# Own tokens' decayed sums in four levels of six products in all instead of three levels of seven, with a reordered opening

## The diff under test

The levels become four: 32 in parts of 16, 16 in parts of 8, 8 in parts of 2, 2 in parts of 1. Slots go from six (and the last level's one) to five (and one): the first two levels have one product each, the third three. There is one gating and one addition more, since each level has its own factor. On TensorE the levels 0 to 2 stand in a row ahead of the turn of unit 8. PSUM banks of the levels and the seam move accordingly. In the opening, the turn of batch 1 follows that of batch 0 directly and the warm-up products come behind both, 10 and 4 of them instead of 12 and 6; on ScalarE the deviation of batch 3 and both first taps of batch 0 come ahead of the copy of batch 2.

```diff
--- before.py
+++ after.py
@@ -36,9 +36,9 @@
 
-LEVELS = [(32, 8), (8, 2), (2, 1)]
+LEVELS = [(32, 16), (16, 8), (8, 2), (2, 1)]
 NL = len(LEVELS)
-SLOTS = [(lv, i) for lv in range(NL - 1) for i in range(1, 4)]
+SLOTS = [(lv, i) for lv in range(NL - 1) for i in range(1, LEVELS[lv][0] // LEVELS[lv][1])]
 NS = len(SLOTS)
 SLOTS_OF = [[s for s, (lv, _) in enumerate(SLOTS) if lv == level] for level in range(NL - 1)] + [[NS]]
 SEAM = NL
@@ -51,8 +51,8 @@
 UNITS_FIRST = [m for m, _ in UNITS[:FIRST]]
 
-WARM_LOAD = 6
-WARM_START, WARM_TURN_YZ, WARM_SCALE, WARM_ROUTE, WARM_HEADS = 12, 1, 4, 2, (2, 2)
+WARM_LOAD = 4
+WARM_START, WARM_TURN_YZ, WARM_SCALE, WARM_ROUTE, WARM_HEADS = 10, 1, 4, 2, (2, 2)
 
 PAIR_AT = [sum(B - d for d in range(lag)) for lag in range(B)]
@@ -223,8 +223,8 @@
 
         DT_BANK = 3
-        LEVEL_BANKS = (1, 5, 1)
-        SEAM_BANKS = (1, 2)
+        LEVEL_BANKS = (5, 1, 2, 1)
+        SEAM_BANKS = (1, 5)
         TOK_BANKS = (4, 0)
         YZT_BANKS = (6, 0)
         O1_BANKS, X1T_BANKS, UP_BANKS, RS_BANK, Y2_BANK, W_GAP_BANK = (3, 4), (0, 6), (1, 2), 3, 5, 3
@@ -411,7 +411,7 @@
                     mm = sums(s, 1, s * H)
                 mm.then_inc(ex_ps, 1)
                 for lv in range(NL + 1):
-                    mm = sums(NS + lv, 3, (B + lv) * H)
+                    mm = sums(NS + lv, 3, (B - 1 + lv) * H)
                 mm.then_inc(ex_ps, 1)
 
             def first_channels(n, b):
@@ -423,8 +423,8 @@
 
             pe.wait_ge(ident_ready, 1)
             transpose_h(0)
+            transpose_h(1)
             keep_warm(WARM_LOAD, FIRST_WARM_BANK)
-            transpose_h(1)
             pe.wait_ge(in_lead, 16)
             pe.wait_ge(hT_sb, 1)
             first_channels(0, 0)
@@ -472,12 +472,14 @@
             def level(lv):
 
                 pe.wait_ge(cbm_ready, 1)
-                if lv == 0:
+                if lv == NL - 1:
+                    pe.wait_ge(ex_sb, 2)
+                elif lv == 0:
+                    pe.wait_ge(z_sb, 1)
+                elif lv == 1:
                     pe.wait_ge(term_ready, 1)
-                if lv == 1:
-                    pe.wait_ge(z_sb, 1)
-                if lv == 2:
-                    pe.wait_ge(ex_sb, 2)
+                else:
+                    pe.wait_ge(past_taps[HALO], UNIT_BANKS.index(LEVEL_BANKS[lv]) + 6)
                 mine = SLOTS_OF[lv]
                 for s in mine:
                     pe.wait_ge(src_ready, s + 1) if s < NS else pe.wait_ge(xsd_ready, 1)
@@ -529,16 +531,17 @@
             past_products()
             past_channels(8)
             past_by_token(4)
-            level(2)
+            level(NL - 1)
             past_products_by_token()
             past_channels(9)
             past_by_token(6)
             past_by_token(7)
             level(0)
+            level(1)
+            level(2)
             past_by_token(8)
-            level(1)
             past_by_token(9)
-            pe.wait_ge(term_ready, 2)
+            pe.wait_ge(term_ready, NL - 1)
             pe.wait_ge(cb_past_sb, 1 + C)
             seam(0, 2)
             seam(2, 1)
@@ -705,11 +708,11 @@
             turned(0)
             deviation(2)
             turned(1)
+            deviation(3)
             act.wait_ge(in_lead, 16)
             first_tap_of_first(0, 0)
-            deviation(3)
+            first_tap_of_first(1, 0)
             turned(2)
-            first_tap_of_first(1, 0)
             turned_last()
             first_tap_of_first(0, 1)
             first_tap_of_first(1, 1)
@@ -745,7 +748,7 @@
             act.wait_ge(scanned, 2)
             act.activation(w_heads[:, :, 0:PAST], dta_from[:, :, 1:], ACT.Exp).then_inc(w_exp, 1)
             first_tap(3)
-            half = B * H
+            half = (B - 1) * H
             act.wait_ge(ex_ps, 1)
             act.activation(ex_slot[:, :, :], PS[:, 1, 0:NS * H].rearrange("p (i h) -> p i h", h=H), ACT.Exp)\
                .then_inc(ex_sb, 1)
@@ -958,8 +961,8 @@
                 .then_inc(own_sum, 1)
             pool.wait_ge(z_sb, 1)
             pool.wait_ge(ex_sb, 2)
-            gate(level_scale[:, 0, :], 0)
-            gate(level_scale[:, 1, :], 1)
+            for lv in range(NL - 1):
+                gate(level_scale[:, lv, :], lv)
             gate(seam_scale[:, :], SEAM)
             pool.wait_ge(norm_mean_ready, 1)
             pool.wait_ge(w_sum_ready, MZ)
@@ -971,14 +974,15 @@
             pool.tensor_tensor(own_term[:, :], own_term[:, :], terms[:, NL - 1, :], ALU.add).then_inc(own_sum, 1)
             pool.wait_ge(own_sum, 2)
             pool.tensor_tensor(y_own[:, :], own_term[:, :], z[:, :], ALU.mult).then_inc(own_sum, 1)
-            pool.wait_ge(own_sum, 3)
-            pool.wait_ge(term_ready, 2)
-            pool.tensor_tensor(y_own[:, :], y_own[:, :], terms[:, 0, :], ALU.add).then_inc(own_sum, 1)
-            pool.wait_ge(own_sum, 4)
-            pool.wait_ge(term_ready, 3)
+            for lv in range(NL - 2):
+                pool.wait_ge(own_sum, 3 + lv)
+                pool.wait_ge(term_ready, 2 + lv)
+                pool.tensor_tensor(y_own[:, :], y_own[:, :], terms[:, lv, :], ALU.add).then_inc(own_sum, 1)
+            pool.wait_ge(own_sum, NL + 1)
+            pool.wait_ge(term_ready, NL)
             for half in range(2):
                 mine = slice(half * HID // 2, (half + 1) * HID // 2)
-                pool.tensor_tensor(y_own[:, mine], y_own[:, mine], terms[:, 1, mine], ALU.add).then_inc(own_sum, 1)
+                pool.tensor_tensor(y_own[:, mine], y_own[:, mine], terms[:, NL - 2, mine], ALU.add).then_inc(own_sum, 1)
 
             pool.wait_ge(ms_ready, 1)
             pool.tensor_tensor(rms[:, :], ms[:, 0:1], mhalf[:, 0:1], ALU.pow).then_inc(rms_ready, 1)
@@ -1137,8 +1141,9 @@
             unit_tap(9, 2)
             unit_tap(9, 3)
             gated_level(0)
+            gated_level(1)
             weigh_past(8)
-            gated_level(1)
+            gated_level(2)
             weigh_past(9)
```

## The program it belongs to

```python
zxbcdt = x @ W_in.T                      # x is layer-normalised
xBC = _causal_conv_silu(xBC, conv_w)     # 4 taps, then SiLU
dt = jax.nn.softplus(dt_raw + dt_bias)
a = (dt * A)
cum = jnp.cumsum(a, axis=2)              # 64 heads
Lmat = jnp.exp(jnp.where(tril, diff, -jnp.inf))
CB = jnp.einsum('bcihn,bcjhn->bcijh', Cc, Bc)
M = CB * Lmat * dtc[:, :, None, :, :]
Yd = jnp.einsum('bcijh,bcjhp->bcihp', M, xs_c)
...
y = (Yd + Yoff) + D * xs
yz = y * (z * jax.nn.sigmoid(z))
yn = yz * jax.lax.rsqrt(jnp.mean(yz * yz, axis=-1, keepdims=True) + EPS) * norm_w
return yn @ W_out.T
```

## Baseline

| what | value |
|---|---|
| median of 3 runs | 78.7 us (78.56 to 78.98) |
| the profiled execution's own time | 78.63 us |
| its span on the slowest core (all: 76.2 to 76.9) | 76.9 us |
| TensorE busy | 70.6 us, 92% |
| VectorE busy | 53.3 us, 69% |
| ScalarE busy | 41.4 us, 54% |
| GpSimd busy | 31.1 us, 40% |
| chain that ended last | TensorE 70%, VectorE 14%, ScalarE 8%, issue 3%, GpSimd 1% |
| lead weights (`lead_sb`) | issued at 2.18 us, landed 6.2 us later |
| granted clock of TensorE | 1.00 in every stretch looked at |

### One profiled run, no edit

The page is one execution under the profiler, slowest core; times in us unless marked ns, Lnnn a source line. Parts: engine busy times, 40 slices in busy tenths (PEclk is TensorE's granted clock), DMA queues, the critical chain, the costliest instruction groups (busy, mean ns, idle before and its releaser), DMA issues.

```text
span 76.9 us, 1463 instructions; the slowest of 8 cores (76.2 to 76.9 us)
## 1 busy us (share of the span) xinstructions
PE 70.6 (92%) x520; PEld 53.1 (69%) x520; DVE 53.3 (69%) x143; ACT 41.4 (54%) x109; POOL 31.1 (40%) x54
## 2 busy tenths in 40 slices
PE   4999998999999999889999999799999989998950
PEld 4999996298455475534665445588998979986840
DVE  0298655999999993999989986718275251628440
ACT  5041558384559989843669892352311052568800
POOL 3000111107628949999999995421200030050000
PEclk9999999999999999999999999999999999999999
DMA  0999899999988953000000000000000000000002
GB/s 13 292 130 251 304 309 281 313 274 245 299 213 208 214 182 144 9 0 0 0 0 0 0 0 0 4 9 0 0 0 0 0 0 0 9 0 0 0 0 68
DMA packets 4135, 7.25 MB, mean 94 GB/s; under 512 B 416, under 2 KB 2208, under 8 KB 4000
## 3 DMA queue, kind: packets, MB, share of 16 engines
q1 hardware_dynamic: 3984, 7.10, 34.3%
q10 hardware_dynamic: 144, 0.07, 0.3%
HBM read 7.03 MB, written 0.13 MB: 93 GB/s over the span
## 4 chain that ended last, share of the span: by engine, by line
PE 70%; DVE 14%; ACT 8%; issue 3%; POOL 1%; DVEq 1%
PE PS L394 11%; PE PS L370 9%; DVE xc L1068 6%; PE PS L579 5%; PE PS L585 5%; PE PS L484 4%; PE PS L611 4%; PE PS L380 4%; PE PS L421 3%; PE PS L500 3%; PE PS L342 3%; PE PS L560 2%; PE PS L452 2%; PE PS L332 2%; ACT xc L738 2%
## 5 line engine op out<-in xcount | busy, mean ns | idle before, releaser
L1068 DVE SCALAR_TENSOR_TENSOR xc<-PS,lead_sb,xc 128x446 f32<-128x446 f32 (+2 forms) x24 | 15.0, 673 | 1.3 <-ACT xc L674 1.2
L370 PE MATMUL PS<-ones 128*128 128x128 f32 x54 | 9.7, 343 | 1.1 <-DVE ones L1005 1.1
L394 PE MATMUL PS<-hT,w_x 128*128 128x448 f32 x24 | 10.3, 552 | 0.0
L370 PEld LDWEIGHTS PS<-ones 128*128 128x128 f32 x54 | 9.0, 255 | 1.1 <-DVE ones L1005 1.1
L738 ACT ACTIVATE xc<-xc 128x448 f32<-128x448 f32 x10 | 5.6, 573 | 3.4 <-DVE xc L1068 3.4
L952 POOL TENSOR_TENSOR src<-xsd,ex_slot 128x512 f32<-128x512 f32 x6 | 6.3, 1082 | 0.0
L500 PEld LDWEIGHTS PS<-ident_sb,xc 128*128 128x128 f32 (+1 forms) x32 | 3.6, 133 | 3.8 <-issue 2.0
L394 PEld LDWEIGHTS PS<-hT,w_x 128*128 128x128 f32 x24 | 4.1, 190 | 2.8 <-issue 2.6
L1105 DVE TENSOR_TENSOR past_src<-PS,w_past 128x512 f32<-128x512 f32 x8 | 5.4, 682 | 0.3 <-PE PS L500 0.3
L674 ACT ACTIVATE xc<-PS,lead_sb 128x448 f32<-128x448 f32 x8 | 5.0, 626 | 1.0 <-PE PS L394 1.0
L484 PE MATMUL PS<-src,cbm 128*128 128x512 f32 x12 | 5.5, 592 | 0.0
(11 more groups left out here) (197 smaller groups left out, 155.1 us busy)
## 6 DMA issues: line engine op xcount, KB each, us to landing
x_all<-in_x_past SPq DMA_DIRECT2D x4, 256.0 KB, 4.0
experts_w<-in_ctxT SPq DMA_DIRECT2D x1, 1024.0 KB, 16.2
w_z<-in_w_z SPq DMA_DIRECT2D x1, 512.0 KB, 10.8
w_out_sb<-in_w_out SPq DMA_DIRECT2D x1, 512.0 KB, 13.2
cb_m<-in_cb_masks SPq DMA_DIRECT2D x1, 448.0 KB, 10.1
w_x<-in_w SPq DMA_DIRECT2D x1, 384.0 KB, 6.1
lead_sb<-in_lead SPq DMA_DIRECT2D x1, 305.0 KB, 6.2
w_qk<-in_w_qk SPq DMA_DIRECT2D x1, 256.0 KB, 10.4
```

The source lines that it names most:

```text
L370: pe.matmul(PS[:, bank, 0:P], ones[:, :], ones[:, :], start=True, stop=True)
L394: mm = pe.matmul(unit_psum(n), w_tile(m, kd), hT[:, kd, 2 * pair:2 * pair + 2, 0:PAST], start=(kd == 0), stop=(kd == KD - 1))
L1068: dve.scalar_tensor_tensor(mine[:, :, tap:], unit_psum(n)[:, :, 0:PAST - tap], conv_w[:, m, HALO - tap:TAPS - tap], mine[:, :, tap:], ALU. ...
```

## A guess before measuring

In the opening, ScalarE's copy bounds the step sizes' start; at the levels VectorE and GpSimd hold the gated sum. 78.7 - 0.5 (opening) - 0.0 (levels) = 78.2 us, range 77.8 to 79.0.

## Timing with the edit

The edit cost 2.4% of the run time.

The changed kernel took 80.96 us (median; 79.84 to 80.99) against 78.76 us before: ratio 1.0239, 95% interval 1.0204 to 1.0275. It is slower by 2.4%, where 78.2 us was forecast. All ratios and intervals here leave out executions in which the cores of one die ran longer at a lower clock or the time lay over 1.5% above the same kernel's fastest, so they differ from the ratio of the medians.

What follows compares the result with a forecast made beforehand.

Steps and rivals of the forecast that it cites:

- the opening: Step sizes' start on TensorE: both first taps moved ahead of batch 2's copy and fewer warm-up products, together 0.5 us off the path.
- the levels: Own tokens' levels: TensorE saves 0.91 us, but VectorE and GpSimd hold the gated sum near 49.7 us: 0.0 us, within 0.2.
- one gate and one addition more: GpSimd: 1.06 and about 1.28 us more against 1.05 us source product and 0.95 us waiting; last halves at 49.6, not 49.04 us.
- the strongest way to a slower time: Ahead of the gated sum's turns TensorE idles 1.5 us or more, its clock falls: about 80.5 us; slower in all 0.14.
- VectorE's last weighing: Weighing of unit 9: with one more gating, five VectorE operations from 44.54 us end near 47.9 us, about 0.2 us sooner.

## Review

### Why the prediction was wrong

**What was forecast.** 78.2 us from 78.7 us: 0.5 us off in the opening, nothing at the levels. Measured were 80.96 us against 78.76 us, ratio 1.0239 (1.0204 to 1.0275).

**The main cause.** GpSimd has one gate and one addition more and one source product less, and it was already close to the path. The sum of the own terms, and with it the gated sum, comes late for TensorE, which with one product less and its levels in one row is done sooner: its last seam product ended at 47.9 us, and at 49.0 us before. TensorE idles 1.65 us ahead of the turns of the gated sum, where it idled 0.47 us. Counted on each core from the start of the step sizes, the last seam product ended 0.81 us sooner (34.65 against 35.46 us) and the first turn started 0.37 us later (36.29 against 35.92 us); these two are the 1.18 us by which the gap grew, and every core has these four figures within 0.03 us.

Behind the gap, from about 51.2 us until shortly before 55 us, TensorE's granted clock is 0.50, 1.2 in place of 2.4 GHz, and the output projection's sixteen matmuls took 3.15 us instead of 2.02 us. With five products that nobody reads put in the gap, and nothing else changed, the kernel took 78.63 us against 78.54 us, ratio 0.9994. So the loss goes when the gap is filled, within the intervals: it is the clock's (1.0239 / 0.9994 is 2.45%, 1.9 us). That TensorE waits for GpSimd's chain there is shown by the kernel without one of its additions (gap 0.68 us, clock kept, ratio 0.9845).

In the profiled execution a core with a fallen clock took 1.2 to 1.6 us longer from the step sizes' start to its end than one that kept it, and one that kept it 0.1 to 0.5 us longer than before. These two make up the 1.7 us that the four levels alone cost, with the opening of before (80.21 us against 78.54 us, ratio 1.0215). The whole change lost 2.2 us on the median. The slowest cores of four of its five executions span 79.1 to 79.3 us; no trace of them was kept, so it isn't known whether the clock alone made them so long.

**The step that failed: what TensorE does while it waits.** The prediction saw that GpSimd would hold the gated sum and that TensorE would be done sooner, and it priced only when the gated sum ends: the idle stretch itself stood in its sum at nothing. It named an idle stretch of 1.5 us or more, a fall of the clock and 80.5 us as the strongest way to a slower time, which is what happened, and gave slower a chance of 0.14. Its own terms gave more than half of that gap. VectorE's last weighing ends near 47.9 us and the seam's last products of 0.65 us (read after the change) come behind it; GpSimd's first half ends at 49.6 - 0.7 = 48.9 us and the sum of 0.54 us comes behind that. This leaves 0.9 us idle, twice the 0.47 us of before. The sum's true length adds 0.4 us.

Two terms were also off in size. Five VectorE operations were added up at their full lengths, 44.54 + 5 x 0.68 = 47.9 us, a last weighing 0.2 us sooner than before. But operations in a row start 0.60 us apart, the five took 3.07 us (44.15 to 47.22 us), and the last weighing ended 0.58 us sooner, counted from the step sizes' start. On GpSimd one gate and one addition more, one source product and 0.95 us of waiting less make 1.06 + 1.28 - 1.05 - 0.95 = 0.34 us, and not the 0.56 us between 49.04 and 49.6 us; the halves ended 0.37 us later by the same count. The gap should have been carried forward as a term of its own. The Trainium skill, "TensorE: Matmul & The Clock Gate", section "HAM oscillation — how this bites in real kernels", tells of a kernel whose waits of 3 to 5 us between bursts of matmuls sent it back to the half clock each time. The trace agrees in kind, and not in size: here the clock fell behind a gap of 1.63 to 1.67 us, on 29 of 40 core records.

**The opening, over-rated in size.** It was put at 0.5 us. Alone it measured 78.31 us against 78.54 us, ratio 0.9964, with an interval of 0.9915 to 1.0013, so that no gain at all is within it. In the six of its ten executions without a core made long at the full clock the median was 78.11 us, 0.4 us less than the 78.54 us of before; as these six are picked after the fact, the gain isn't shown. The step sizes started 0.24 us (the whole change) and 0.37 us (the opening alone) sooner on the mean of eight cores. The order no longer held them: with the whole change they started 3.48 to 3.51 us behind VectorE's statistics of batch 3 on every core, and before 3.52 to 4.41 us. On core 0 the load set those statistics: they began at 9.78 us, after 0.53 us of waiting for the DMA of that batch, and on the same core of the kernel before they could start at 9.32 us without a wait. A gain that is bounded next by a load differs from core to core, and the slowest core sets the time: with the opening alone the latest start moved only from 13.55 to 13.40 us.

**The levels, said to come out even.** Apart from the clock they cost a little: the kernel with the filled gap against the opening alone gives 0.9994 - 0.9964 = 0.3%, 0.24 us, a difference of two ratios whose intervals overlap. In the trace they cost more than the 0.0 us, within 0.2, of the prediction: with the four levels alone, on a core that kept its clock, the second turn of the gated sum started 37.19 us behind the step sizes, and before 36.69 us, 0.5 us later. The term that was mis-sized is VectorE's sum of the first half, put at its old length of 0.54 us. It started at 48.49 us, right after GpSimd's first half, and took 0.93 us; the same instruction for the second half, with GpSimd idle, took 0.42 us. Its end lay 0.29 us behind the end of GpSimd's second half (47.73 + 1.40 = 49.13 us), as if it ran only once that was done. In all seven kernels, on every core, this sum ended 0.27 to 0.29 us behind GpSimd's halves, whether it took about 0.54, 0.80 or 0.93 us. This fits the Trainium skill, "GPSIMD Engine Reference", section "1. Specifications", by which GpSimd shares its SBUF interfaces with VectorE and the two contend where a VectorE instruction has two SBUF inputs, as this one has; no run here separates it from another cause. Releasing the first half early thus bought nothing: its sum waited for the second half all the same.

**What stays open.** In the kernel before with its sum made late by a dead multiplication the gap was 1.69 us, and the clock fell on 8 of 32 core records, not on 29 of 40. The changed kernel also has a gap of 0.21 us just ahead of the last seam products, and 0.3 us less TensorE work between 46 and 48 us (1.70 us on its core 0, and 2.00 us in the kernel with the late sum). That this makes the difference wasn't tried. It is also open why cores with the same gap differ, and why one or two cores are 1.0 to 1.6 us longer than the rest, at the full clock, in four of ten executions of the opening alone and of the kernel with the filled gap, and in one of nineteen before.

### What to carry to other kernels

A change that frees TensorE ahead of a wait for another engine isn't neutral because the wait's end stays put: write down the idle stretch it leaves, and treat one that grows from half a microsecond to more than one and a half (here from 0.47 to 1.65 us) as a risk to the clock of what follows. A few products that nobody reads are a cheap test of this, and here they took the loss away (ratio 1.0239 to 0.9994). Shortening the pacing engine's chain would be worth more: 1.28 us less on GpSimd brought the ratio to 0.9845, in a kernel that leaves out a term of the result.

### What the runs showed of the hardware

- The clock falls late and lasts: in the changed kernel's core 0 the gap lay from 47.9 to 49.56 us, the first turns of the gated sum ran at the full clock, the granted clock fell at about 51.2 us and was back at 1.00 before 55 us.
- Cores with the same gap (1.63 to 1.67 us) differ: in one execution six fell and two didn't. The three kernels whose profiles show gaps of 0.24 to 0.69 us at the same place (the gap filled, the opening alone, one addition less) kept the clock in all of 192 core records.
- VectorE's 128x256 sum of two SBUF tiles took 0.42 us with GpSimd idle. Where GpSimd's additions still had 0.25, 0.52 and 0.64 us to run at its start it took 0.54, 0.80 and 0.93 us.
- VectorE operations of 0.68 us in a row started 0.60 us apart: five took 3.07 us, not 3.4 us.
